# Layer norm, block-masked projection and gated low-rank projection: the output computed with weights stationary and 512 tokens moving

### What does this kernel compute?

```python
xn = _layernorm(x, axis=-1)                      # x: 8 x 2048 x 4096, f32
bm = mask.reshape(Nb, 32, Kb, 32).sum(axis=(1, 3)) > 0
w = weight with each 32 x 32 block that bm switches off set to 0
attn = einsum('bsk,nk->bsn', xn, w) + bias       # 4096 x 4096 weights
q, k = xn @ Wq.T, xn @ Wk.T                      # 8 experts x 32
g = softmax((q * k).sum(-1) / sqrt(32))          # one weight per expert
h = einsum('bsi,eri->bser', xn, A)               # 8 experts x 16
ffn = xn @ W.T + b + einsum('bse,bser,eor->bso', g, h, Bm)
return x + attn + ffn
```

### What does the change do?

- The weights become the stationary operand in sub-chunks of 128 output columns (32 of them, 4 units each). One output piece is 128 columns x 512 tokens: 32 matmuls that move 512 tokens, as four runs of 128 (one of each tile), and a low-rank matmul. There are 128 pieces as before.
- Two pieces of x that hold neighbouring tokens are written interleaved in bf16, so a 32-bit word holds two tokens of one feature; after the transpose neighbouring tokens of a tile lie side by side in XN.
- The first four pieces share units 0 to 3; then the pieces follow one another in plain order. VectorE mixes up to 12 units ahead.
- Mask sums come in 16 groups of 8 units (before: 8 groups of 16).
- The bias is one number per partition; VectorE adds it in the eviction. GpSimd's adds and the broadcast loads of the bias go. Residual buffers: 9 for 7.

```diff
-    xn = XN.ap().bitcast(BF16).rearrange("p (t j k two) -> p t j two k", t=NT, j=NJ, two=2)
+    xn = XN.ap().bitcast(BF16).rearrange("p (t b k) -> p t b k", t=NT, b=32)
...
     def xb(s):
-        b = s % 4
-        return R2.ap()[:, b * 512:(b + 1) * 512]
+        k = s % 4
+        pairs = xb_words(k // 2).bitcast(BF16).rearrange("p (k two) -> p two k", two=2)
+        return pairs[:, k % 2, :]
...
-                for k in turn_order(r):
-                    s = 4 * r + k
-                    v.wait_ge(S[applied(s)[0]], applied(s)[1])
-                    v.transpose(xn_words[:, r, :, k * 32:(k + 1) * 32],
-                                xb(s).rearrange("p (j i) -> p j i", i=32))\
-                        .then_inc(S["v_x"], 1)
+                for half in range(2):
+                    for s in (4 * r + 2 * half, 4 * r + 2 * half + 1):
+                        v.wait_ge(S[applied(s)[0]], applied(s)[1])
+                    words = xb_words(half).rearrange("p (b i) -> p b i", i=32)
+                    for b in (0, 16):
+                        v.transpose(xn_words[:, r, b:b + 16, half * 32:(half + 1) * 32],
+                                    words[:, b:b + 16, :]).then_inc(S["v_x"], 1)
...
             def evac(j):
                 v.wait_ge(S["p_acc"], j + 1)
-                v.wait_ge(S["g_xb"], j + 1)
-                v.tensor_tensor(xres(j), bank(j % 7), xres(j), op=ALU.add)\
-                    .then_inc(S["v_ev"], 1)
+                v.wait_ge(S["xr%d" % (j % NXR)], 16 * (j // NXR + 1))
+                if j == 0:
+                    v.wait_ge(S["g_bias"], 1)
+                v.scalar_tensor_tensor(xres(j), out_bank(j), bias_of(j // 4), xres(j),
+                                       op0=ALU.add, op1=ALU.add).then_inc(S["v_ev"], 1)
...
+            u = 8
+            for j in range(NOUT):
                 evac(j)
...
+                while u < mixed_by(j):
+                    mix(u)
+                    u += 1
...
-            def main(j, u, two):
-
-                ti = j % NT
-                return t.matmul(bank(j % 7), xn[:, ti, u % NJ, two, :],
-                                wc[:, u % RING, two, :],
-                                start=(u % NJ == 0 and two == 0), stop=False)
+            def main(j, v):
+
+                u = 4 * (j // 4) + v
+                if j % 4 == 0:
+                    t.wait_ge(S["v_mix"], u + 1)
+                g = j % 4
+                for b in range(8):
+                    at = (u % RING) * 1024 + b * 128
+                    mm = t.matmul(out_bank(j).rearrange("p (t k) -> p t k", t=4),
+                                  WR.ap()[:, at:at + 128],
+                                  xn[:, 4 * g:4 * g + 4, 8 * v + b, :],
+                                  start=(v == 0 and b == 0), stop=False)
+                if j % 4 == 3:
+                    mm.then_inc(S["p_free"], 1)
...
-            for u in range(14):
-                t.wait_ge(S["v_mix"], u + 1)
-                for two in range(2):
-                    for j in (1, 2, 3, 4, 5, 0, 6) if u == 0 and two == 0 else range(FIRST):
...
+            for v in range(4):
+                for j in range(4):
+                    if v == 0:
+                        t.wait_ge(S["v_post"], j + 12)
+                    main(j, v)
...
+            for j in range(4, NOUT):
+                if j in (4, 5):
+                    t.wait_ge(S["a_h"], j - 1)
+                elif j == 6:
+                    t.wait_ge(S["v_post"], NT)
+                else:
+                    t.wait_ge(S["v_ev"], j - 6)
+                for v in range(4):
+                    main(j, v)
+                low_rank(j)
```

More of the change, by code:

```diff
@@ L20 @@
 NSUB = 64
-NCH = 8
 NJ = 16
+NS = 32
+NU = 4 * NS
+NOUT = 4 * NS
+NHALF = NU // 8
 NSTG = 6
-NXR = 7
+NLENT = 16
 NXR2 = 4
-NLENT = 16
+NXR = 9
 RING = 20
@@ L44, with on_pool, on_act @@
 V_STEP = [6, 7, 8, 9, 10, 11, 12, 13, 14, 15]
+def on_pool(ti):
+    return (0, 2) if ON_POOL[ti] == 2 else (0, 2, 3)
+def on_act(ti):
+    return (1, 3) if ON_POOL[ti] == 2 else (1,)
 def stats_done(ti):
@@ L71, in applied, with masks_by, masks_at @@
     before = sum(ON_POOL[:ti])
-    if k < ON_POOL[ti]:
-        return "g_app", before + k + 1
-    return "a_app", 4 * ti - before + k - ON_POOL[ti] + 1
+    if k in on_pool(ti):
+        return "g_app", before + on_pool(ti).index(k) + 1
+    return "a_app", 4 * ti - before + on_act(ti).index(k) + 1
 def lent_tile(slot):
     return NT - 1 - (slot - NSTG) // 2
+def masks_by(u):
+    return min(FIRST_MASKS + 2 * max(u - 3, 0), u + MASK_LEAD, NU) if u >= 0 else FIRST_MASKS
+def masks_at(u):
+    return range(masks_by(u - 1), masks_by(u))
 def staging_plan():
@@ L105, in staging_plan @@
         for _ in range(MASKS_BEHIND[ti]):
-            put(("m", 0, m), "v_mask", m + 1, ti)
+            put(("m", m), "v_mask", m + 1, ti)
             m += 1
[L108 to L117, removed]
+    for u in range(NU):
+        for m in masks_at(u):
+            put(("m", m), "v_mask", m + 1)
+        put(("w", u), "v_mix", u + 1)
+        put(("W", u), "v_mix", u + 1)
     return slot_of, use_of, wait_for
@@ L126, in in_own_tile, with blocks_behind, mixed_by @@
             if SLOT["x", s] >= NSTG and lent_tile(SLOT["x", s]) == r]
[L129 to L148, removed]
+def blocks_behind(j):
+    if j == 6:
+        return 2
+    h, rest = divmod(j + 12, 8)
+    return h if rest == 0 and 3 <= h < NHALF else None
+def mixed_by(step):
+    return min(step + 9 + min(step // 2, 3), NU)
 def build_nc():
@@ L259, in build_nc, with bme, ms, out_bank @@
     junk = WH.ap()[:, 1024:2048]
-    def bme(c):
-        return BME.ap()[:, (c % 2) * 256:(c % 2) * 256 + 256]
+    def bme(h):
+        return BME.ap()[:, (h % 2) * 256:(h % 2) * 256 + 256]
+    def ms(h):
+        return MS.ap()[:, (h % 2) * 256:(h % 2) * 256 + 256]
+    block_ps = bank(7)[:, 256:512]
+    def out_bank(j):
+        return bank((j + 1) % 7)
     es = ExitStack()
@@ L302, in _ @@
                     sync.dma_start(idb_sb.ap(), idb_d).then_inc(S["c_ld"], 16)
+                    sync.dma_start(BIAS.ap()[:, 0:2 * NS], bias_d).then_inc(S["c_ld"], 16)
                 for _ in range(MASKS_BEHIND[ti]):
-                    load(("m", 0, m), mask_d[0, m].bitcast(F32))
+                    load(("m", m), mask_d[m].bitcast(F32))
                     m += 1
[L306 to L315, removed]
+            for u in range(NU):
+                for m in masks_at(u):
+                    load(("m", m), mask_d[m].bitcast(F32))
+                load(("w", u), wa_d[u])
+                load(("W", u), wf_d[u])
         @blk.gpsimd
@@ L336, in normalise @@
             def normalise(r):
-                for k in range(ON_POOL[r]):
+                g.wait_ge(S["v_rs"], r + 1)
+                for k in on_pool(r):
                     s = 4 * r + k
-                    if k == 0:
-                        g.wait_ge(S["v_rs"], r + 1)
                     if r:
                         g.wait_ge(S["v_x"], xb_free(s))
-                    g.tensor_scalar(xb(s).bitcast(BF16), stage(("x", s)), rstd_t(r)[:, k:k + 1],
+                    g.tensor_scalar(xb(s), stage(("x", s)), rstd_t(r)[:, k:k + 1],
                                     nmr_t(r)[:, k:k + 1], op0=ALU.mult, op1=ALU.add)\
@@ L401, in _ @@
             g.wait_ge(S["v_wx"], 1)
-            bias_load(1)
             bmt_load(1)
[L404 to L414, removed]
+            for c in range(2, 8):
+                g.wait_ge(S["p_acc"], 16 * (c - 1))
+                bmt_load(c)
         @blk.scalar
@@ L439, in normalise @@
                 a.wait_ge(S["v_rs"], r + 1)
-                for k in range(ON_POOL[r], 4):
+                for k in on_act(r):
                     s = 4 * r + k
@@ L485, in res_load @@
             def res_load(j):
-                a.dma_start(xres(j), xr_d[j // NT, j % NT]).then_inc(S["xr%d" % (j % NXR)], 16)
-            for j in range(NXR2):
-                res_load(j)
+                a.dma_start(xres(j), xr_d[j]).then_inc(S["xr%d" % (j % NXR)], 16)
             scores_q(11)
@@ L498, in _ @@
             a.activation(ex, sc, AF.Exp, bias=0.0, scale=1.0).then_inc(S["a_exp"], 1)
+            a.wait_ge(S["v_mix"], 4)
+            for j in range(NXR2):
+                res_load(j)
             a.wait_ge(S["p_tr"], 2)
@@ L501, in _ @@
                 res_load(j)
-            for j in range(NTILE):
+            for j in range(NOUT):
                 a.wait_ge(S["v_ev"], j + 1)
-                a.dma_start(out_d[j // NT, j % NT], xres(j)).then_inc(S["ot%d" % (j % NXR)], 16)
-                if 1 <= j and j - 1 + NXR < NTILE:
+                a.dma_start(out_d[j], xres(j)).then_inc(S["ot%d" % (j % NXR)], 16)
+                if 1 <= j and j - 1 + NXR < NOUT:
                     a.wait_ge(S["ot%d" % ((j - 1) % NXR)], 16 * ((j - 1) // NXR + 1))
@@ L508, in _ @@
             for b in range(NXR):
-                a.wait_ge(S["ot%d" % b], 16 * len(range(b, NTILE, NXR)))
```

(186 more changed lines are left out.)

141 lines of the change are left out of this document (67 added, 74 removed).

### What does the profiler show before the change?

One profiled execution on the slowest core, in us unless ns is written; L12 is line 12 of the kernel. 1 busy time (PEld: TensorE's weight loads), 2 busy tenths in 40 slices (PEclk: granted clock), 3 DMA queues, 4 the chain that ended last, 5 costly groups with the idle time before them and its releaser, 6 DMA issues.

```text
span 1135.1 us, 14864 instructions; the slowest of 8 cores (1125.4 to 1135.1 us)
## 1 busy us (share of the span) xinstructions
PE 1071.8 (94%) x4920; PEld 483.3 (43%) x4920; DVE 696.0 (61%) x773; ACT 106.4 (9%) x196; POOL 270.3 (24%) x248
## 2 busy tenths in 40 slices
PE   0579999989999999999999999999999999999998
PEld 0234444434444444444444444444444444444443
DVE  2366987877777558655865586548654865485001
ACT  3465671000000000000000000000000000000000
POOL 2245441030222121212221122121221221222110
PEclk9879999999999999999999999999999999999999
DMA  9999769999999989997999799978997999885222
GB/s 239 240 292 330 259 203 275 280 291 324 327 318 332 314 285 305 297 338 269 295 307 340 260 299 319 330 258 296 308 324 281 286 323 309 292 285 197 74 74 74
DMA packets 106267, 313.59 MB, mean 276 GB/s; under 512 B 12112, under 2 KB 13264, under 8 KB 106192
## 3 DMA queue, kind: packets, MB, share of 16 engines
q1 hardware_dynamic: 64800, 234.98, 62.5%
q10 hardware_dynamic: 37008, 67.19, 17.2%
q0 software_dynamic: 4384, 10.49, 5.8%
HBM read 285.34 MB, written 33.55 MB: 281 GB/s over the span
## 4 chain that ended last, share of the span: by engine, by line
PE 73%; DMA 14%; DVE 6%; issue 3%; POOL 2%; ACT 1%; SPq 0%; DVEq 0%; ACTq 0%; POOLq 0%
PE PS L775 67%; DMA STG<-wf 6%; DMA STG<-mask 3%; PE PS L727 3%; PE PS L785 2%; DVE STG L590 2%; POOL R L343 1%; DMA XN<-xs 1%; DMA STG<-xs 1%; DMA WR<-wqk 1%; DVE WR L603 1%; DVE MS L573 1%; DVE XN L548 1%; DMA STG<-wa 1%; PE PS L745 0%
## 5 line engine op out<-in xcount | busy, mean ns | idle before, releaser
L775 PE MATMUL PS<-WR,XN 128*128 128x512 bf16 x4096 | 909.3, 379 | 9.1 <-DVE WR L603 6.6
L775 PEld LDWEIGHTS PS<-WR,XN 128*128 128x128 bf16 x4096 | 400.5, 98 | 494.6 <-issue 15.8
L603 DVE TENSOR_TENSOR WR<-STG 128x1024 bf16<-128x1024 f32 x128 | 185.8, 1451 | 37.3 <-DMA STG<-wf 25.4
L413 POOL TENSOR_TENSOR XR<-XR,R 128x512 f32<-128x512 f32 x74 | 106.4, 1455 | 364.8 <-DMA XR<-xr 364.8
L590 DVE TENSOR_TENSOR STG<-STG,BME 128x1024 f32<-128x1024 f32 x128 | 172.1, 1345 | 21.3 <-DMA STG<-wa 20.0
L573 DVE TENSOR_REDUCE MS<-STG 128x16 bf16<-128x1024 int32 (+1 forms) x122 | 144.9, 1208 | 58.2 <-DMA STG<-mask 57.7
L413 POOL TENSOR_TENSOR R<-R 128x512 f32<-128x512 f32 x54 | 80.6, 1493 | 272.9 <-DMA R<-xr 272.9
L610 DVE TENSOR_TENSOR XR<-PS,XR 128x512 f32<-128x512 f32 x74 | 50.9, 689 | 146.3 <-PE PS L785 146.0
L727 PE MATMUL PS<-WR,XN 128*128 128x512 bf16 x512 | 124.5, 403 | 13.3 <-DVE XN L548 11.8
L610 DVE TENSOR_TENSOR R<-PS,R 128x512 f32<-128x512 f32 x54 | 37.1, 687 | 97.5 <-PE PS L785 97.5
L727 PEld LDWEIGHTS PS<-WR,XN 128*128 128x128 bf16 x512 | 52.6, 105 | 78.0 <-issue 27.2
(11 more groups left out here) (53 smaller groups left out, 235.4 us busy)
## 6 DMA issues: line engine op xcount, KB each, us to landing
STG<-wa SPq DMA_DIRECT2D x128, 512.0 KB, 7.3
STG<-wf SPq DMA_DIRECT2D x128, 512.0 KB, 8.6
STG<-mask SPq DMA_DIRECT2D x122, 512.0 KB, 11.2
XN<-xs SPq DMA_DIRECT2D x38, 512.0 KB, 15.3
XR<-xr ACTq DMA_DIRECT2D x74, 256.0 KB, 8.7
out<-XR ACTq DMA_DIRECT2D x74, 256.0 KB, 7.4
R<-xr ACTq DMA_DIRECT2D x54, 256.0 KB, 7.7
out<-R ACTq DMA_DIRECT2D x54, 256.0 KB, 7.0
```

Of the source, the lines that this page charges most:

```text
L413: g.tensor_tensor(xres(j), xres(j), bias_c(c), op=ALU.add)\
L603: v.tensor_tensor(WR.ap()[:, (u % RING) * 1024:(u % RING + 1) * 1024], stage(("w", c, j)), stage(("W", c, j)), op=ALU.add)\
L775: return t.matmul(bank(j % 7), xn[:, ti, u % NJ, two, :], wc[:, u % RING, two, :], start=(u % NJ == 0 and two == 0), stop=False)
```

### How long did it take before?

| | before |
|---|---|
| time, median of 3 | 1138.53 us |
| span of the profiled execution, slowest core | 1135.1 us |
| spans of all cores | 1125.4 to 1135.1 us |
| TensorE matmuls busy | 1071.8 us (94%) |
| VectorE busy | 696.0 us (61%) |
| GpSimd busy | 270.3 us (24%), of it bias adds 187.0 us |
| ScalarE busy | 106.4 us (9%) |
| main matmuls (line 775) | 4096, 909.3 us busy, 9.1 us idle before them |
| moved by DMA | 313.59 MB, mean 276 GB/s |
| time to landing of a mask, weight, W load | 11.2, 7.3, 8.6 us |

### What did the forecast say?

TensorE was taken as the bound once its work is staged, with gains in the opening of the main stage: 1138.5 - 13 = 1125 us, the 1.3 us gain and 2 us cost left out. Range 1118 to 1166 us.

### What happened to the run time?

Run time went up by 1.4%.

The changed kernel takes 1154.28 us (median of 4 runs, 1153.62 to 1156.64) against 1138.76 us before in the same comparison: 1.014 times as long, 95% interval 1.0128 to 1.0152. It is 15.5 us slower. The time lies inside the stated range, the direction is not the one that was forecast.

The account below looks back on a forecast made before the run.

Parts of the forecast that it names:

- the steady stage: Main stage once work is staged: TensorE never idle (120.00 us busy of 120); 4096 main and 128 low-rank matmuls kept.
- the step between tokens and not the four runs: Matmuls with tokens moving: 0.226 against 0.216 us, held likelier to come from the two-element step, which the change removes.
- strongest way to the slower side: Main matmuls: if four separate runs cost the 10 ns, 4096 pay 41 us, about 1166 us; slower at all: 0.30.
- So most of the 13 us goes: Opening of main stage: TensorE's waits for weights, 9.2 us plus some 4 us in smaller gaps, mostly vanish.
- a short wait for units 4 to 7: Opening of main stage: this wait and 8 more block sums together cost 2 us.
- the ends: h matmuls give back about 1.3 us; final eviction and store stay; bias work leaving GpSimd was not on the path.

### Why was the prediction wrong?

**The main cause.** The change made the kernel slower mainly because in the opening of its main stage TensorE stands in front of small matmuls that add up the mask sums of eight units of weights, and its queue holds these ten to twelve output pieces before it multiplies by the weights that they switch. It reached the one for units 16 to 23 at 269 us, behind output piece 6, and waited 9.2 us for the sum of mask 23, while the next piece needed only units 4 to 7, mixed by 250 us. With this sum two pieces later, all behind it four pieces later and nothing else changed, the spans fell by 14.4 us, to 1.7 us above the kernel before, and the waits at these sums from 13.1 us to at most 2.2 on any core. (These and the spans below are medians of the cores whose mean granted clock was at least 0.975, set against the kernel before measured beside them.) So the extra time is not the cost of the new roles of the operands. The account by stage: a main stage in which TensorE never waits takes 913.8 us. The kernel before took 927.6 and so lost some 13.8, the changed kernel took 936.9 and lost 23.1, which is 9.3 us more; the stage ahead of it took 5.9 us more.

**Right: the steady stage.** The prediction said that TensorE is the bound once its work is staged, and that the change keeps its matmuls. 558 of them fill 120 us before and after.

**Right: the step between tokens and not the four runs.** The prediction saw 0.226 us for moving tokens two elements apart in four runs, and 0.216 for contiguous weights, and held the step for the cause. With the step gone and the four runs kept, main and h matmuls take 0.216 us. Its strongest way to the slower side, 41 us for separate runs and 1166 us in all, did not exist. The time still landed inside the range that this fear had widened, for other reasons; that was luck.

**Wrong: "So most of the 13 us goes".** The prediction took some 13 us as lost to TensorE's waits for weights in the opening, and that size was right: 13.8. It let them go by comparing rates: a unit of weights now feeds 32 matmuls (6.9 us), and the transfers bring it with masks and residuals in that time, so TensorE would not wait. The rate was right too; with the mask sums later and six more masks loaded ahead of the first weights TensorE waits nowhere in the main stage. What failed is the step from the rate to the wait: in the changed kernel as it was, the loss did not shrink but grew to 23.1 us, since a rate says nothing of what the queue asks for first. By the end of the long wait the transfers had brought 24 masks and 12 units, for a TensorE that had used 8 units. The order of the queues must be read with the rate: which piece waits for which load, and how much stands ahead of that load.

**Wrong size: "a short wait for units 4 to 7".** It was put, with eight more block sums, at 2 us; the changed kernel waited 0.6 + 5.2 us there, and 0.85 us for mask 15. Its source lies earlier. VectorE's queue, shown with start, duration and idle time before:

```profile
194.78 1.23 DVE L604 TENSOR_TENSOR WR<-STG 128x1024 bf16<-128x1024 f32 x1
202.59 0.42 DVE L554 TENSOR_TENSOR R<-PS,R 128x256 f32<-128x256 f32 x1 [6.58 <-ACT R L451]
...
210.77 0.29 DVE L666 TENSOR_REDUCE SMALL<-R 128x16 f32<-128x128 f32 x1 [4.46 <-ACT R L492]
...
213.73 1.22 DVE L604 TENSOR_TENSOR WR<-STG 128x1024 bf16<-128x1024 f32 x1
```

and the queue that issues the loads:

```profile
196.08 0.80 SPq L308 DMA_DIRECT2D STG<-mask  x2
215.02 0.33 SPq L308 DMA_DIRECT2D STG<-wa  x1
```

Between 196 and 214 us VectorE finishes no unit, as scores and softmax stand ahead in its queue and wait for ScalarE (6.58 and 4.46 us); so no staging slot comes free, and no load is issued for 18 us. The kernel before summed six masks ahead of its first unit and finished four units between the steps of scores and softmax, so its slots kept turning; it moved 296 GB/s in 180 to 220 us, the changed kernel 133. With six more masks loaded ahead of the weights and summed by VectorE before its first unit, and nothing else changed, the waits for units 4 to 7 vanished and the spans fell by 9.9 us.

**Missed: the interleaved write.** The prediction gave the first stage no cost at all. To pair two tokens in a word, GpSimd and ScalarE write every second bf16 element, and each of the 64 writes takes 1493 instead of 1195 ns on GpSimd, or 1519 instead of 1232 on ScalarE. With the plain write put back alone, the main stage began 5.3 us sooner and was no shorter; the spans fell by 3.7 us as they stand, and by 5.3 against the kernel before measured beside them. The row of the 1195 ns write was on the page before; the line of the diff that makes its output strided was not priced.

**Right: the ends.** The h matmuls gave back their 10 ns each (1.3 us, which the prediction's sum leaves out together with the 2 us of waits, as they nearly cancel), the tail stayed (4.3 us against 4.2), and the bias adds that left GpSimd gave nothing back in the steady stage, where 120 us hold the same 558 matmuls.

Put together: with the six masks ahead and the sums later, the spans are 8.0 us under those of the kernel before, and 5.3 us for the write would make some 13, the size of the predicted gain. That last sum is worked out, not run: the plain write puts the values in the wrong places, so its cost belongs to this layout. Nor is the 8.0 us shown for the whole program, as in every execution of that kernel (1144.6 to 1146.7 us) other cores, at a clock of 0.963 to 0.965, ended last.

### What carries over to other kernels?

When a change gives TensorE more work per load, compare rates, and then walk each in-order queue through the opening: for every small instruction that waits for a load, ask when its result is wanted, and put it no earlier than that. A stage that hands over to the next must keep consuming its staging slots; work that waits for another engine (a softmax) belongs behind or between consumers, not ahead of them. And price the write that makes a layout as well as the read that profits from it.

### What did the runs show of the hardware?

- A step of two bf16 elements costs on both sides here: 0.226 against 0.216 us for an h matmul that moves 512 tokens in four runs (before and after the change), 1493 against 1195 ns on GpSimd and 1519 against 1231 ns on ScalarE for a write of 1024 elements. Four separate contiguous runs of 128 elements cost the matmul nothing against 512 contiguous ones (0.216 us both).
- The Trainium skill, "SBUF — State Buffer", section "Door 1: The DMA port swizzle (why `[64,N]` ≈ `[32,N]`)", says that SBUF has lines of 16 bytes, that at least two accesses in a line are needed for full bandwidth, and that a step of up to 8 bf16 elements is free. By that a step of two, with four accesses in a line, would be free. The measurements above differ from it, and they decide.
- VectorE's add of two staged tensors fell from a mean of 1451 to 1225 ns, and its multiplication by the block switches from 1345 to 1220, once GpSimd no longer added the bias beside them. No run isolates this. The Trainium skill, same page, section "Who interferes with whom", says that a VectorE instruction with two SBUF inputs contends with a GpSimd instruction that reads SBUF; the two traces agree. It did not shorten the kernel, as VectorE was not the bound.
- An idle stretch of 9.2 us cost TensorE another 2.1 us, as the 32 matmuls behind it ran partly at the lower level of the clock, 1.2 GHz (8.97 us instead of 6.91, at a mean granted clock of 0.77).
